# The running sum over the scan states moves from VectorE to GpSimd in the selective-scan stage of a two-layer transformer/Mamba block

## The chip, the cores and the metric

The kernel runs on 8 cores of one Trainium2 chip, one launch, all cores with the same program. Each core takes one of the 8 sequences of the batch. The metric is the device time in microseconds (us) of the slowest core. Engines are named as in the profile: PE is TensorE, DVE is VectorE, ACT is ScalarE, POOL is GpSimd, SP is SyncE (here only an issuer of DMAs; its rows are marked SPq).

## The reference, cut to what matters

Per sequence x is 2048 x 1024. Four blocks follow each other, each closed by a residual and a layernorm: attention with 16 heads, a mixture of 8 experts, a selective scan (the one that the change touches), and a ternary-weight MLP. The scan block:

```python
xz = x @ W_in                          # [L, 2*2048]
xp, z = jnp.split(xz, 2, axis=-1)
x_dbl = xp @ W_xproj                   # 64 + 16 + 16 columns
dlt, Bm, Cm = jnp.split(x_dbl, [64, 80], axis=-1)
delta = jnp.clip(softplus(dlt @ W_dt + b_dt), 0.001, 0.1)
A = -jnp.exp(A_log)                    # [2048, 16]
def step(h, inp):                      # scan over time, h: [2048, 16]
    x_t, dt_t, B_t, C_t = inp
    h = (1.0 + A*dt_t) * h + B_t * dt_t * x_t
    y_t = jnp.sum(C_t * h, axis=-1)    # the sum over the 16 states
y = (y + D * xp) * silu(z)
return y @ W_out
```

## The kernel before, in words

The program is written as five queues, one for each engine, filled in program order by a small helper, `Sched` (L34 to L92). `s.emit(engine, fn)` appends an instruction that increments the engine's semaphore when it is complete, and returns a token; `s.wait(engine, token)` appends a wait for that token to an engine's queue, unless that engine has waited for as much already. Each engine works through its own queue in order. Nothing is reordered: the order is the one of the Python loops.

The stages of the program run one after the other, with a barrier between them. The scan stage is the third. It cuts the 2048 time steps into 2 chunks of `TC` = 1024 and the 2048 channels into 8 groups of 256 (`NQ` = 8, `NDH` = 2 tiles of 128 partitions). A pair of chunk and group is called a quarter, so there are 16 of them. Data lie channel by partition, time along the free axis; a tile of a quarter is 128 x 2048 f32 (two channel tiles of 1024 steps side by side).

`consume(qi, nxt)` works on one quarter. It starts `y_ch` as D times xp (L1113) and makes dt times xp (`dxp_ch`, L1117). Then it loops over the 16 states `s_`, and every turn of the loop (called a step here; 16 x 16 = 256 in all) does this:

- SP loads the rows B and C of the next state, broadcast over the partitions, into `bcb`, which has two slots for B and two for C (`issue_bcast`). The load waits until the slot's last readers are done: `G['bc_rd'][slot]` and `G['bc_rd'][2 + slot]`.
- ACT makes `a_sl` = 1 + A dt, two instructions of 128 x 1024 (L1155), after the scans of the step before have read `a_sl`.
- DVE multiplies `dxp_ch` by B into `b_sl0` or `b_sl1`, by turns (L1163), waits for ACT, and runs the recurrence over time in place, two scan instructions (L1175). It copies the last column to `h_state` (L1182), multiplies by C in place (L1188), and adds the result to `y_ch` (L1195).

At the end of the quarter DVE multiplies `y_ch` by silu(z) (L1206) and casts it to bf16 (L1210); PE multiplies it with W_out (L1225) and DVE adds that to `ao_ch` (L1240, or L1247 with the layernorm in the last group of a chunk). Between the steps of one quarter, `HOOKS` puts the preparation of the next quarter into the queues: exponent, clip and logarithm for dt (L1030, L1039 on DVE after step 1, L1047), the products for xp (L1057, L1069) and z (L1084, L1097).

Three tokens carry the order around L1195. `acc_prev` makes each addition follow the one before, since all write `y_ch`. `G['ab1'][s_ % 2]` makes L1163 of step s+2 wait for the addition of step s, since it overwrites the same `b_sl`. `G['bc_rd'][2 + slot]` holds back the load of the next C row into the slot. In all of the kernel, GpSimd has no other work than four tiny memsets at its start.

Of the kernel before, what the change touches and what calls it, by code (L numbers as in the profile page):

```python
# [94 lines left out]
def build_program(stop_after=STOP_AFTER):  # L95
# [44 lines left out]
    s = Sched(nc, es)  # L140
# [613 lines left out]
    if stop_after not in ("x1", "x2"):  # L754
# [125 lines left out]
        for dc in range(16):  # L880
# [45 lines left out]
        G = dict(x2r_guard=[None, None], x2T_guard=None, dlt_guard=None,  # L926
                 bc_rd=[None, None, None, None], bcw_tok=None, pbig_guard=None,
                 xd_guard=None, wip_guard=None, wo_guard=None,
                 ao_guard=None, ao_par=[None, None], x3guards=[], prev_ln3=None,
                 dtp_rd_s=[None, None], dtp_rd_v=[None, None],  # L930
                 zs_rd=[None, None], y_guard=None, dxp_guard=None, xp_rd=None,
                 pbig_free=None, ab0=None, ab1=[None, None], hs_guard=None,
                 dltev={}, xdbl={})
        PQ = {}

        def dt2(qp):
            return dt_ch[:, qp * NDH * TC:(qp + 1) * NDH * TC]
# [166 lines left out]
        def consume(qi, nxt):  # L1104
# [19 lines left out]
            acc_prev = yv  # L1124
            bcast_tok = [None, None, None, None]

            def issue_bcast(s_):
                slot = s_ % 2
                s.wait("sync", G['bc_rd'][slot])
                s.wait("sync", G['bc_rd'][2 + slot])  # L1130
                s.wait("sync", G['bcw_tok'])
                bcast_tok[slot] = dma(
                    "sync", bcb[:, slot * TC:(slot + 1) * TC],
                    bc_scr[s_:s_ + 1, k * TC:(k + 1) * TC].partition_broadcast(128),
                    "bcr%d" % slot)
                bcast_tok[2 + slot] = dma(
                    "sync", bcb[:, (2 + slot) * TC:(3 + slot) * TC],
                    bc_scr[16 + s_:17 + s_, k * TC:(k + 1) * TC].partition_broadcast(128),
                    "bcc%d" % slot)
# [3 lines left out]
            for s_ in range(16):  # L1143
                slot = s_ % 2
                bld = bcast_tok[slot]
                cld = bcast_tok[2 + slot]
                if s_ < 15:
                    issue_bcast(s_ + 1)
                s.wait("scalar", G['ab0'])
                s.wait("scalar", PQ[qi]['dt_done'])  # L1150
                s.wait("scalar", a_done)
                amk = []
                for j in range(NDH):
                    dc = dh * NDH + j
                    amk.append(s.emit("scalar", lambda h, j=j, dc=dc, s_=s_, d=dt2(qp): h.activation(  # L1155
                        out=a_sl[:, j * TC:(j + 1) * TC], in_=d[:, j * TC:(j + 1) * TC],
                        func=AF.Copy, scale=A_all[:, dc * DS + s_: dc * DS + s_ + 1],
                        bias=1.0)))
                bs = b_sl0 if (s_ % 2 == 0) else b_sl1
                s.wait("vector", bld)  # L1160
                s.wait("vector", dxpv)
                s.wait("vector", G['ab1'][s_ % 2])
                bmk = s.emit("vector", lambda h, slot=slot, bs=bs: h.tensor_tensor(  # L1163
                    out=bs[:].rearrange("p (j t) -> p j t", t=TC),
                    in0=dxp_ch[:].rearrange("p (j t) -> p j t", t=TC),
                    in1=bcb[:, slot * TC:(slot + 1) * TC].unsqueeze(1)
                        .broadcast_to([128, NDH, TC]), op=ALU.mult))
                G['bc_rd'][slot] = bmk
                s.wait("vector", G['hs_guard'])
                s.wait("vector", amk[-1])  # L1170
                s.wait("vector", bmk)
                scn = []
                for j in range(NDH):
                    dc = dh * NDH + j
                    scn.append(s.emit("vector", lambda h, j=j, dc=dc, s_=s_, bs=bs: h.tensor_tensor_scan(  # L1175
                        out=bs[:, j * TC:(j + 1) * TC], data0=a_sl[:, j * TC:(j + 1) * TC],
                        data1=bs[:, j * TC:(j + 1) * TC],
                        initial=h_state[:, dc * DS + s_: dc * DS + s_ + 1],
                        op0=ALU.mult, op1=ALU.add)))
                G['ab0'] = scn[-1]  # L1180
                s.wait("vector", scn[-1])
                G['hs_guard'] = s.emit("vector", lambda h, dh=dh, s_=s_, bs=bs: h.tensor_copy(  # L1182
                    out=h_state[:].rearrange("p (d s) -> p d s", s=DS)[
                        :, dh * NDH:(dh + 1) * NDH, s_:s_ + 1],
                    in_=bs[:].rearrange("p (j t) -> p j t", t=TC)[:, :, TC - 1:TC]))
                s.wait("vector", cld)
                s.wait("vector", G['hs_guard'])
                cm = s.emit("vector", lambda h, slot=slot, bs=bs: h.tensor_tensor(  # L1188
                    out=bs[:].rearrange("p (j t) -> p j t", t=TC),
                    in0=bs[:].rearrange("p (j t) -> p j t", t=TC),  # L1190
                    in1=bcb[:, (2 + slot) * TC:(3 + slot) * TC].unsqueeze(1)
                        .broadcast_to([128, NDH, TC]), op=ALU.mult))
                s.wait("vector", acc_prev)
                s.wait("vector", cm)
                acc_prev = s.emit("vector", lambda h, bs=bs: h.tensor_tensor(  # L1195
                    out=y_ch[:], in0=y_ch[:], in1=bs[:], op=ALU.add))
                G['bc_rd'][2 + slot] = acc_prev
                G['ab1'][s_ % 2] = acc_prev
                if nxt is not None and s_ in HOOKS:
                    HOOKS[s_](nxt)  # L1200
# [81 lines left out]
        for qi in range(NQT):  # L1282
            if qi + 1 < NQT:
                if quarters[qi + 1][1] == 0:
                    chunk_stage(quarters[qi + 1][0], G['pbig_free'])
                produce_prescan(qi + 1)
                consume(qi, qi + 1)
            else:
                consume(qi, None)
# [574 lines left out]
```

How the kernel before makes its waits and increments, by code:

```python
            def wrapped(h, fn=fn, sem=sem, inc=inc):  # L56
                fn(h).then_inc(sem, inc)
# [12 lines left out]
    def wait(self, consumer, tok):  # L70
        if tok is None:
            return
        key, val = tok
        if val <= 0:
            return
        if self.last_wait[consumer].get(key, 0) >= val:
            return
        self.last_wait[consumer][key] = val
        sem = self.sems[key]
        self.q[consumer].append(lambda h, sem=sem, val=val: h.wait_ge(sem, val))
```

## Time and profile before

| what | value |
|---|---|
| median of 2 runs, slowest core | 9838.86 us (9791.11 and 9886.61) |
| the profiled execution, slowest core | 9895.26 us |
| its span on core 7, first to last instruction | 9893.7 us |
| spans of the 8 cores | 9758.7 to 9893.7 us |
| DVE busy in the span | 6244.6 us, 63% |
| PE busy in the span | 3577.8 us, 36% |
| ACT busy in the span | 1872.9 us, 19% |
| POOL busy in the span | 0.2 us |

The busy times are those of core 7, the slowest of the profiled execution. A share over the whole span mixes stages of different kind; the scan stage, roughly from 3255 to 6770 us, has to be read by itself.

### The profile page before, as it was taken

How to read it: one execution, taken by the hardware profiler on the slowest of the kernel's cores; microseconds unless marked ns; L12 is line 12 of the kernel's file. 1: busy time of each engine (PE TensorE's matmuls, PEld its weight loads, DVE VectorE, ACT ScalarE, POOL GpSimd, SP SyncE). 2: the span in 40 equal slices, each digit the busy share in tenths (PEclk: the TensorE clock that was granted, in tenths of full speed). 3: DMA queues.
4: the chain of work that ended last, by engine and by line, in shares of the span. 5: the costliest groups of instructions: out<-in, count | busy, mean ns of one | idle time of the engine just before them, and what ended most of it. 6: DMA issues, size and time to landing. Idle time of an engine off the chain costs nothing.

```text
span 9893.7 us, 48314 instructions; the slowest of 8 cores (9758.7 to 9893.7 us)
## 1 busy us (share of the span) xinstructions
PE 3577.8 (36%) x13683; PEld 1387.6 (14%) x13683; DVE 6244.6 (63%) x4796; ACT 1872.9 (19%) x2102; POOL 0.2 (0%) x4
## 2 busy tenths in 40 slices
PE   6666645999931111111211111100006653122222
PEld 3211112333311000000000000000002321001111
DVE  2455543222231799999779999997773432577776
ACT  0222321111111222222222222211102111111111
POOL 0000000000000000000000000000000000000000
PEclk9555556888865565555555555555557876555555
DMA  2000013111115222222222222222231111100000
GB/s 77 16 0 0 0 38 92 55 65 60 54 63 179 90 79 87 89 87 85 90 92 91 89 81 83 87 85 93 91 130 55 57 69 57 38 22 26 26 26 21
DMA packets 237112, 648.94 MB, mean 66 GB/s; under 512 B 31291, under 2 KB 97068, under 8 KB 230516
## 3 DMA queue, kind: packets, MB, share of 16 engines
q1 hardware_dynamic: 236852, 645.86, 19.6%
q8 instruction: 116, 1.90, 0.1%
q14 instruction: 144, 1.18, 0.0%
HBM read 582.58 MB, written 63.18 MB: 65 GB/s over the span
## 4 chain that ended last, share of the span: by engine, by line
DVE 49%; PE 26%; issue 10%; DMA 7%; ACT 6%; DVEq 1%; SPq 1%; ACTq 0%
DVE b_sl L1175 12%; DVE b_sl L1188 6%; DVE b_sl L1163 6%; DVE qd2B L1389 5%; PE p_hB L671 5%; PE p_eoB L702 5%; DVE ternB L1385 3%; PE p_gA L1571 2%; PE p_uA L1576 2%; DVE rb L443 2%; ACT attbuf L438 2%; DVE zbuf L432 2%; DVE qdD L1389 1%; PE p_mmA L332 1%; PE p_z L447 1%
## 5 line engine op out<-in xcount | busy, mean ns | idle before, releaser
L1175 DVE TENSOR_TENSOR_SCAN b_sl<-a_sl,h_state,b_sl 128x1024 f32<-128x1024 f32 x512 | 1175.6, 2337 | 43.4 <-ACT a_sl L1155 16.5
L1155 ACT ACTIVATE a_sl<-dt_ch,A_all 128x1024 f32<-128x1024 f32 x512 | 560.1, 1141 | 2301.4 <-DVE b_sl L1175 2291.4
L1225 PE MATMUL p_aoC<-wob,ybf 128*128 128x512 bf16 x512 | 167.9, 475 | 1897.8 <-DVE ybf L1210 1797.8
L1163 DVE TENSOR_TENSOR b_sl<-dxp_ch,bcb 128x2048 f32<-128x2048 f32 x256 | 584.8, 2284 | 73.0 <-DMA bcb<-bc_scr 71.6
L1188 DVE TENSOR_TENSOR b_sl<-b_sl,bcb 128x2048 f32<-128x2048 f32 x256 | 586.7, 2292 | 28.5 <-DVE h_state L1182 2.5
L1195 DVE TENSOR_TENSOR y_ch<-y_ch,b_sl 128x2048 f32<-128x2048 f32 x256 | 586.7, 2292 | 26.9 <-DVE b_sl L1188 0.5
L702 PE MATMUL p_eoB<-w2b,hTe 128*128 128x512 bf16 x2048 | 537.3, 410 | 0.0
L1084 PE MATMUL p_bigC<-x2Tc,wipz 128*128 128x512 bf16 x512 | 146.5, 457 | 1075.9 <-DMA wipz<-win_scr 1004.2
L432 DVE SCALAR_TENSOR_TENSOR zbuf<-c_alibi,p_z 128x1024 f32<-128x1024 f32 (+7 forms) x384 | 337.8, 907 | 307.6 <-PE p_z L415 156.5
L671 PE MATMUL p_hB<-xT_hold,w1b 128*128 128x512 bf16 x2048 | 499.2, 412 | 0.3 <-DVE w1b L644 0.3
L1735 PE MATMUL p_trB<-c_ident_bf,qbf2B 128*128 128x128 bf16 x512 | 74.9, 302 | 1048.6 <-DVE qbf2B L1723 877.9
L1389 DVE SCALAR_TENSOR_TENSOR qd2B<-ternB,qd2B 128x2048 f32<-128x2048 f32 x192 | 440.1, 2292 | 20.0
L438 ACT ACTIVATE attbuf<-zbuf 128x2048 bf16<-128x2048 f32 (+15 forms) x256 | 284.2, 1110 | 664.9 <-DVE zbuf L432 395.3
L716 DVE SCALAR_TENSOR_TENSOR moe_acc<-p_eoB,gw_all,moe_acc 128x1024 f32<-128x1024 f32 x112 | 143.2, 1283 | 391.0 <-PE p_eoB L702 363.1
L1225 PEld LDWEIGHTS p_aoC<-wob,ybf 128*128 128x128 bf16 x512 | 50.4, 112 | 2014.5 <-issue 1997.0
L415 PE MATMUL p_z<-qkT 64*128 64x512 bf16 (+3 forms) x640 | 276.3, 549 | 94.8 <-DVE attnoT L456 69.1
L391 PE MATMUL p_av<-attbuf,v_store 128*65 128x512 bf16 (+3 forms) x640 | 278.8, 559 | 86.3 <-ACT attbuf L438 83.8
L644 DVE CAST w1b<-wstgB 128x1024 bf16<-128x1024 f32 x64 | 42.2, 691 | 396.5 <-PE p_hB L671 352.6
L1586 DVE SCALAR_TENSOR_TENSOR gubA<-p_uA,fu_all,sgbA 128x512 bf16<-128x512 f32 x128 | 96.1, 751 | 276.4 <-ACT sgbA L1582 276.4
L1753 PE MATMUL p_dnB<-wdT,xq2T 128*128 128x512 bf16 x1024 | 258.3, 420 | 14.3 <-ACT xq2T L1742 14.3
L1571 PE MATMUL p_gA<-wgT,xqT 128*128 128x512 bf16 x1024 | 255.4, 395 | 7.2 <-ACT wuT L1555 7.2
L671 PEld LDWEIGHTS p_hB<-xT_hold,w1b 128*128 128x128 bf16 x2048 | 212.7, 104 | 282.7 <-issue 177.8
(197 smaller groups left out, 5627.4 us busy)
## 6 DMA issues: line engine op xcount, KB each, us to landing
bcb<-bc_scr SPq DMA_DIRECT2D x512, 512.0 KB, 4.6
wstgB<-W SPq DMA_DIRECT2D x128, 512.0 KB, 5.8
wstgC<-W_in SPq DMA_DIRECT2D x16, 1024.0 KB, 6.5
x2r<-x_scr SPq DMA_DIRECT2D x32, 512.0 KB, 4.0
wipz<-win_scr SPq DMA_DIRECT2D x256, 64.0 KB, 4.6
wrowD<-w_gate SPq DMA_DIRECT2D x32, 512.0 KB, 4.0
wrowD<-w_up SPq DMA_DIRECT2D x32, 512.0 KB, 4.0
wrowD<-w_down SPq DMA_DIRECT2D x8, 2048.0 KB, 9.2
```

The source lines that it names most:

```text
L432: zf_buf[ch] = s.emit("vector", lambda h, zb=zb, sl=slope, off=off, cw=cw: h.scalar_tensor_tensor(out=zb[:, off:off + cw], in0=alibi[:, of ...
L438: exp_sc[sc] = s.emit("scalar", lambda h, zb=zb, ab=ab: h.activation(out=ab, in_=zb, func=AF.Exp))
L671: mt = s.emit("tensor", lambda h, pz=pz, cc=cc, hc=hc, tb=tb: h.matmul(out=pz, lhsT=w1b[:, cc * DM + hc * 128: cc * DM + (hc + 1) * 128], ...
L702: mt = s.emit("tensor", lambda h, hc=hc, db=db, tch=tch, peo=peo: h.matmul(out=peo[:, db * 512:(db + 1) * 512], lhsT=hTe[:, hc * T + tch * ...
L1155: amk.append(s.emit("scalar", lambda h, j=j, dc=dc, s_=s_, d=dt2(qp): h.activation(out=a_sl[:, j * TC:(j + 1) * TC], in_=d[:, j * TC:(j + ...
L1163: bmk = s.emit("vector", lambda h, slot=slot, bs=bs: h.tensor_tensor(out=bs[:].rearrange("p (j t) -> p j t", t=TC), in0=dxp_ch[:].rearrang ...
L1175: scn.append(s.emit("vector", lambda h, j=j, dc=dc, s_=s_, bs=bs: h.tensor_tensor_scan(out=bs[:, j * TC:(j + 1) * TC], data0=a_sl[:, j * T ...
L1188: cm = s.emit("vector", lambda h, slot=slot, bs=bs: h.tensor_tensor(out=bs[:].rearrange("p (j t) -> p j t", t=TC), in0=bs[:].rearrange("p ...
L1195: acc_prev = s.emit("vector", lambda h, bs=bs: h.tensor_tensor(out=y_ch[:], in0=y_ch[:], in1=bs[:], op=ALU.add))
L1385: st = s.emit("vector", lambda h, srcd=srcd, k_=k_: h.tensor_scalar(out=stp_ap, in0=srcd, scalar1=float(k_) - 0.5, scalar2=float(k_), op0= ...
L1389: t = s.emit("vector", lambda h, srcd=srcd, k_=k_: h.scalar_tensor_tensor(out=d_ap, in0=stp_ap, scalar=-1.0, in1=srcd, op0=ALU.mult, op1=A ...
L1571: s.emit("tensor", lambda h, ic=ic, tch=tch, pg=pg, wgT=wgT: h.matmul(out=pg, lhsT=xqT[:, ic * T + tch * 128: ic * T + (tch + 1) * 128], r ...
```

## The change

The addition L1195 is issued on GpSimd instead of VectorE, with its two waits. The load of the next C row now waits for the multiplication L1188 alone, which is the last reader of the C slot. Two waits that follow from tokens change their engine without an edit: L1163 waits (from the third step of a quarter on) for GpSimd's addition of two steps ago, and L1206 waits for GpSimd's last addition of the quarter.

```diff
-                s.wait("vector", acc_prev)
-                s.wait("vector", cm)
-                acc_prev = s.emit("vector", lambda h, bs=bs: h.tensor_tensor(
+                s.wait("gpsimd", acc_prev)
+                s.wait("gpsimd", cm)
+                acc_prev = s.emit("gpsimd", lambda h, bs=bs: h.tensor_tensor(
                     out=y_ch[:], in0=y_ch[:], in1=bs[:], op=ALU.add))
-                G['bc_rd'][2 + slot] = acc_prev
+                G['bc_rd'][2 + slot] = cm
                 G['ab1'][s_ % 2] = acc_prev
```

On DVE, one step in the middle of the first quarter and the start of the next one, before:

```order
L1188 TENSOR_TENSOR b_sl<-b_sl,bcb 128x2048 [waits sem_bcc0,sem_vector]
L1195 TENSOR_TENSOR y_ch<-y_ch,b_sl 128x2048 [waits sem_vector]
L1163 TENSOR_TENSOR b_sl<-dxp_ch,bcb 128x2048 [waits sem_bcr1]
L1175 SCALAR_TENSOR_TENSOR b_sl<-a_sl,h_state,b_sl 128x1024 [waits sem_scalar,sem_vector]
L1175 SCALAR_TENSOR_TENSOR b_sl<-a_sl,h_state,b_sl 128x1024
L1182 COPY h_state<-b_sl 128x2 [waits sem_vector]
L1188 TENSOR_TENSOR b_sl<-b_sl,bcb 128x2048 [waits sem_bcc1,sem_vector]
L1195 TENSOR_TENSOR y_ch<-y_ch,b_sl 128x2048 [waits sem_vector]
L1206 TENSOR_TENSOR y_ch<-y_ch,zs_ch 128x2048 [waits sem_vector]
```

The same place on DVE, which is the last step of the quarter and what follows it, now:

```order
L1188 TENSOR_TENSOR b_sl<-b_sl,bcb 128x2048 [waits sem_bcc0,sem_vector]
L1163 TENSOR_TENSOR b_sl<-dxp_ch,bcb 128x2048 [waits sem_bcr1,sem_gpsimd]
L1175 SCALAR_TENSOR_TENSOR b_sl<-a_sl,h_state,b_sl 128x1024 [waits sem_scalar,sem_vector]
L1175 SCALAR_TENSOR_TENSOR b_sl<-a_sl,h_state,b_sl 128x1024
L1182 COPY h_state<-b_sl 128x2 [waits sem_vector]
L1188 TENSOR_TENSOR b_sl<-b_sl,bcb 128x2048 [waits sem_bcc1,sem_vector]
L1206 TENSOR_TENSOR y_ch<-y_ch,zs_ch 128x2048 [waits sem_gpsimd]
L1210 CAST ybf<-y_ch 128x2048 [waits sem_vector]
```

L1163 follows directly on L1188, and both it and L1206 name GpSimd's semaphore. On POOL, whose queue was empty in this stage before, three steps in a row now read:

```order
L1195 TENSOR_TENSOR y_ch<-y_ch,b_sl1 128x2048 [waits sem_gpsimd,sem_vector]
L1195 TENSOR_TENSOR y_ch<-y_ch,b_sl0 128x2048 [waits sem_gpsimd,sem_vector]
L1195 TENSOR_TENSOR y_ch<-y_ch,b_sl1 128x2048 [waits sem_gpsimd,sem_vector]
```

They alternate between the two `b_sl` buffers, and each waits for its predecessor on GpSimd and for L1188 on VectorE. The queue of ACT is the same as before; the order of SP's queue too.

## Rows read from the trace of the kernel before

**Rows 1.** Busy time by stage: before, in and after the scan stage
```profile
core 7: us, PE busy (x) PEld busy (x) DVE busy (x) ACT busy (x) POOL busy (x), PEclk, DMA share, GB/s
0.00:3255.00 3255.00, 2172.82 (x7585) 777.49 (x7586) 1134.84 (x1195) 627.20 (x773) 0.20 (x4) 0.69 0.16 54
3255.00:6770.00 3515.00, 465.96 (x1581) 171.23 (x1580) 3244.70 (x1804) 754.94 (x676) 0.00 (x0) 0.56 0.27 87
6770.00:9893.70 3123.70, 939.00 (x4520) 438.90 (x4518) 1865.10 (x1797) 490.71 (x654) 0.00 (x0) 0.61 0.16 54
```

**Rows 2.** DVE's groups by line, 3255 to 6770 us: busy, mean ns, idle before
```profile
L1175 DVE TENSOR_TENSOR_SCAN b_sl<-a_sl,h_state,b_sl 128x1024 f32<-128x1024 f32 x512 | 1175.6, 2337 | 43.4 <-ACT a_sl L1155 16.5 <-DVE b_sl L1163 0.5
L1195 DVE TENSOR_TENSOR y_ch<-y_ch,b_sl 128x2048 f32<-128x2048 f32 x256 | 586.7, 2292 | 26.9 <-DVE b_sl L1188 0.5
L1188 DVE TENSOR_TENSOR b_sl<-b_sl,bcb 128x2048 f32<-128x2048 f32 x256 | 586.7, 2292 | 28.5 <-DVE h_state L1182 2.5
L1163 DVE TENSOR_TENSOR b_sl<-dxp_ch,bcb 128x2048 f32<-128x2048 f32 x256 | 584.8, 2284 | 73.0 <-DMA bcb<-bc_scr 71.6
L1039 DVE TENSOR_SCALAR dt_ch<-dt_ch 128x2048 f32<-128x2048 f32 x15 | 18.3, 1219 | 0.0
```

**Rows 3.** Timeline of DVE over one step: start us, duration us, what
```profile
5336.31 0.17 DVE L1182 COPY h_state<-b_sl 128x2 f32<-128x2 f32 x1
5336.58 2.29 DVE L1188 TENSOR_TENSOR b_sl<-b_sl,bcb 128x2048 f32<-128x2048 f32 x1
5338.98 2.29 DVE L1195 TENSOR_TENSOR y_ch<-y_ch,b_sl 128x2048 f32<-128x2048 f32 x1
5341.19 2.28 DVE L1163 TENSOR_TENSOR b_sl<-dxp_ch,bcb 128x2048 f32<-128x2048 f32 x1
5343.57 4.59 DVE L1175 TENSOR_TENSOR_SCAN b_sl<-a_sl,h_state,b_sl 128x1024 f32<-128x1024 f32 x2
5348.27 0.17 DVE L1182 COPY h_state<-b_sl 128x2 f32<-128x2 f32 x1
5348.54 2.29 DVE L1188 TENSOR_TENSOR b_sl<-b_sl,bcb 128x2048 f32<-128x2048 f32 x1
```

**Rows 4.** Timeline of DVE at the end of a quarter
```profile
5480.12 2.29 DVE L1188 TENSOR_TENSOR b_sl<-b_sl,bcb 128x2048 f32<-128x2048 f32 x1
5482.51 2.29 DVE L1195 TENSOR_TENSOR y_ch<-y_ch,b_sl 128x2048 f32<-128x2048 f32 x1
5484.91 2.29 DVE L1206 TENSOR_TENSOR y_ch<-y_ch,zs_ch 128x2048 f32<-128x2048 f32 x1
```

**Rows 5.** Timeline of ACT around steps with other work, brackets: idle before
```profile
5348.26 2.19 ACT L1155 ACTIVATE a_sl<-dt_ch,A_all 128x1024 f32<-128x1024 f32 x2 [9.77 <-DVE b_sl L1175]
5350.35 1.85 ACT L1069 ACTIVATE xp_ch<-p_bigC 128x2048 f32<-128x2048 f32 x1
...
5386.35 1.28 ACT L1097 ACT_TABLE_LOAD   x1
5387.64 1.88 ACT L1097 ACTIVATE zs_ch<-p_bigC 128x2048 f32<-128x2048 f32 x1
```

**Rows 6.** SP's waits, 3255 to 6770 us: us in total, times, longest
```profile
SPq L80 <- DVE y_ch L1195: 2364.6, 250, 17.9
SPq L80 <- DVE b_sl L1163: 573.5, 223, 22.7
```

**Rows 7.** DMA issues of the whole span: KB each, us to landing
```profile
bcb<-bc_scr SPq DMA_DIRECT2D x512, 512.0 KB, 4.6
```

**Rows 8.** Line L1195: durations min/median/max, first and last start
```profile
L1195 DVE TENSOR_TENSOR y_ch<-y_ch,b_sl x256: 2291/2292/2293, 3273.3 to 6763.4; 128x2048 f32<-128x2048 f32 x128
```

**Rows 9.** All of POOL's instructions in the trace
```profile
0.49 0.10 POOL L96 MEMSET const-float32-0.0<- 128x1 f32 x1 [0.49 <-issue]
0.52 0.10 POOL L96 MEMSET const-float32-1.0<- 128x1 f32 x1
0.55 0.10 POOL L96 MEMSET const-bfloat16-1.0<- 128x1 bf16 x1
0.58 0.10 POOL L96 MEMSET const-uint8-127<- 128x1 uint8 x1
```

## The prediction, made before the changed kernel had run

> **What bounds the kernel now.** I read the busy time by stage first [rows 1]: in the scan stage, 3515 us of the span of 9893.7, DVE is busy for 3244.70 us (92%), PE for 466, ACT for 755, POOL for nothing. Nowhere else is one engine so close to the length of its stage, and only this stage holds the changed line. Next, DVE's groups by line there [rows 2]: four groups make up 2934 us, and L1195, the line that moves, is one of them: 256 instructions of 2292 ns, 586.7 us. The idle time before all four is 172 us together, of which 71.6 us is three waits for a DMA and 16.5 us waits for ACT. So DVE waits for almost nobody; its own queue sets the length.
>
> Then the timeline of one step [rows 3]. From one L1188 (5336.58) to the next (5348.54) are 11.96 us. What a line costs on the path is the distance between starts, since the short overlap of two unconnected instructions and the gap of about 0.10 us before a dependent one do not show in its duration. L1188 to L1195 is 2.40 us, L1195 to L1163 is 2.21 us, L1163 to the scans 2.38 us, the scans to the copy 4.70 us, the copy to L1188 0.27 us.
>
> **The change part by part.**
>
> *The addition leaves DVE.* L1163 needs nothing of the addition just before it (it writes the other b_sl), so it can follow L1188 as it follows L1195 now, after 2.21 us. What goes is the 2.40 us of the dependent pair, 2.39 as the mean of the pair in rows 3 and 4 (2.40 and 2.39). A bare step is then 11.96 - 2.39 = 9.57 us. That holds for 15 steps of each quarter, 240 in all: 240 x 2.39 = 573.6 us. In the 16th step the addition stays on the path: L1206 needs y_ch, and follows it now by 2.40 us after 2.29 us of work [rows 4]. There 16 x 2.29 = 36.6 us of DVE work go and GpSimd's come in. Off DVE, together: 610.2 us.
>
> *The addition on GpSimd.* The trace has no price: POOL has run four memsets of 128x1 [rows 9]. Call the duration D and bound it by rows. Low end: ACT moves 128x2048 f32 with one input in 1.85 us [rows 5]. High end: DVE's slowest line, the scan, takes 2.34 us for 1024 columns, so 4.68 for 2048; an engine that also takes its two operands one after the other would need twice that, 9.35. Value: twice DVE's own addition of 2.29 us [rows 8], D = 4.58, because DVE does a one-input pass over 128x2048 in 1.22 us (L1039) and a two-input one in 2.28 to 2.29 [rows 2]; a second operand costs a second pass even there, and I expect an engine programmed for general work to be no better than half of it.
> The Trainium skill has a price for just this instruction (GPSIMD Engine Reference, section 3.1): 4497 ns for a tensor_tensor add over 2048 f32 columns, against 2293 ns on VectorE. The latter is L1195's own duration to the ns; the former no row here can show. With it the sum below would be 21 us smaller.
>
> *Where D lies.* By the waits alone it lies beside DVE's work: the addition of step s must be done only when L1163 of step s+2 starts, some 9.5 us after L1188 of step s has ended. But while it runs, DVE is in a two-input instruction: of the bare 9.57 us, L1163, L1188 and the two scans take 2.28 + 2.29 + 4.59 = 9.16 us, and all of these read both operands from SBUF. The 1.22 us of the one-input L1039 against 2.29 says that DVE has two read paths and that a one-input f32 instruction uses both for one tensor; a two-input one has none to spare. If GpSimd's reads go through one of those paths and an instruction keeps the path until it ends, then the two engines exclude each other. The order would be: L1188 ends, L1163 starts at once since it waits for nothing, the addition is held; L1163 ends, the scans need its semaphore (0.10 us), the addition is first and takes D; then the scans. Every D stands in DVE's way, in all 256 steps. That is my forecast.
> The Trainium skill states this rule (SBUF — State Buffer, section "Who interferes with whom"): a VectorE instruction with two SBUF inputs contends with a GpSimd instruction that reads SBUF, whichever issues first has the shared interface for its whole instruction, and the other blocks. No row here shows it, as POOL never read anything. It is the rule that speaks against this change.
>
> Sum: 256 x 4.58 = 1172.5 us in, 610.2 us out: +562 us. The gap of 0.10 us before the scans exists already, so I add no hand-over. At D = 1.85 it would be 256 x 1.85 - 610 = -137 us; at 9.35, +1783 us.
>
> *The edits that follow.* The C row's load is released by L1188 instead of L1195. SP now spends 2364.6 us waiting for L1195 [rows 6], which only says that its loads are held until the slot is free; a load lands 4.6 us after issue [rows 7] and is read a step later, 9.57 us even if nothing interferes. Nothing either way; if that cover went, 256 times the missing part of 4.6 us would show before L1163. ACT: its queue is unchanged; a_sl takes 2.19 us [rows 5] from the last scan on, and DVE needs it after the copy, L1188 and L1163, 0.27 + 2.21 + 2.38 = 4.9 us later, instead of 7.3. The xp and z work (1.85 and 1.28 + 1.88 us) sits behind a_sl, and before the next a_sl there is still a step of at least 9.57 us. Nothing, unless such work were ahead of it. The added wait of L1163 on GpSimd holds DVE's whole queue, and ACT and SP behind it, but it is met two steps later; it costs something only if D exceeds about 9.4 us.
>
> **The numbers.** The profiled execution took 9895.26 us, its span and 1.6 us around it: 9895 + 562 = 10,457 us. It was 56 us (0.6%) above the median of the two runs, 9838.86; on the median the forecast is 9839 + 562 = 10,401, told as 10,400 us.
>
> **The rivals.**
>
> *No exclusion: the addition is hidden (faster).* 240 steps fall to 9.57 us, and only 16 additions show, each D instead of 2.29: -573.6 + 16 x 2.29 = -537 us, so 9,302 us. For it: ACT runs a_sl at the same time as L1188 and L1195, and the latter keeps to 2291 to 2293 ns in all 256 [rows 8], so one more reader of SBUF need not disturb DVE. Against it: ACT has never had to share with DVE here, and POOL was not tried. It decides from the point where D fits beside DVE: it holds for any D below 9.4 us. A half-way form gives the same: if only L1163 and L1188 exclude GpSimd and the scans (twice the time per column) do not, D = 4.58 fits under the scans' 4.59.
>
> *Sharing by turns (no change).* Both engines slow down by what the other reads, instruction by instruction. The scans leave half of a path free, 2.3 us of 4.59; of D = 4.58 another 2.3 us would be taken from DVE. A step is 9.57 + 2.3 = 11.87, 0.09 less than now: 240 x -0.09 + 16 x 2.29 = +15 us, so 9,854 us.
>
> *A slow GpSimd (slower still).* With exclusion and D = 5.55 it is 256 x 5.55 - 610 = +811 us, 10,650. Without exclusion, D above 9.4 makes GpSimd the bound; only a D near 12 us would lose time.
>
> **How the numbers follow.** Exclusion 0.76, hidden 0.17, by turns 0.07. Within exclusion, D below 3.15 us would stay within 2% (256 x 3.15 - 610 = 196 us); I give that 0.02 and a D above 5.55 us 0.03. Two per cent, 197 us, is about what a measurement of this kernel can tell from no change. So: slower by over 2% 0.74, within 2% 0.09, faster by over 2% 0.17. The likeliest case alone, D from 4.0 to 5.55, spans 10,250 to 10,650 us. The range that leaves out 2 in 10 reaches down to the case by turns and no further, 9,820 to 10,650 us; outside are the hidden case and the slow GpSimd.
>
> **What would show it.** In the profile after, POOL should show 256 instructions at L1195. Exclusion: a step of 9.57 + 4.58 = 14.15 us from L1188 to L1188; the scans' idle time or duration, or that of one of their neighbours, is longer by D in every step, with GpSimd in between; DVE's idle plus stretched time grows by about 1170 us while 587 us of work leave it; the scan stage is about 4080 us long. Hidden: a step of 9.6 us, DVE's durations unchanged, 4.7 us of idle time before L1206, a stage of about 2980 us. By turns: the durations of L1163, L1188 and the scans are all longer and the step stays near 12 us. The stages before 3255 us and after 6770 us keep their lengths in each case. The forecast is wrong if DVE's two-input instructions run at 2.29 us beside a running addition, or if D is far from 4.58 us.

## The result and the profile after

The changed kernel is slower: a median of 10,322.04 us (11 runs) against 9809.68 us for the kernel before (10 runs), a ratio of 1.0485, 95% interval 1.0438 to 1.0531. Some runs of every kernel are in a slower state, a few per cent longer, and the ratios, here and below, leave them out, while the medians are of all runs. On 9809.68 us the ratio is 476 us, between 430 and 521 (the medians are 512 apart). The forecast was 10,400 us and slower. The profiled execution after took 10,279.08 us, its slowest core (core 0) a span of 10,277.6 us.

Busy time by stage, after, in the columns of [rows 1]:

```profile
0.00:3200.00 3200.00, 2106.93 (x7583) 765.75 (x7583) 1135.37 (x1195) 626.62 (x773) 0.20 (x4) 0.71 0.16 55
3200.00:7145.00 3945.00, 466.31 (x1580) 171.68 (x1580) 3631.65 (x1548) 755.12 (x677) 1594.12 (x256) 0.55 0.27 78
7145.00:10277.60 3132.60, 936.57 (x4520) 437.85 (x4520) 1866.72 (x1798) 490.52 (x654) 0.00 (x0) 0.61 0.16 54
```

Against [rows 1] the scan stage has grown, and the others have not. 256 instructions have left DVE (1804 to 1548), and yet DVE's busy time in the stage has risen from 3244.70 to 3631.65 us. I measure the stage from the start of the first L1163 to the start of the last L1206 (or of the same two instructions, where an edit shifts the lines): 3497 to 3502 us on the eight cores before, 3931 to 3936 us after, +434 us on the two slowest cores (3502.2 and 3936.0). That is a ratio of 1.044 on 9809.68 by itself, inside the interval. The profiled pair differs by 384 us only, because the stages ahead of the scan took from 3138 to 3264 us on the eight cores before, and from 3136 to 3206 after, with the slowest core of before at the upper end. So the stage's length tells kernels apart better than a single total, and the experiments below are read by it.

The groups of the page, after:

```profile
L1195 POOL TENSOR_TENSOR y_ch<-y_ch,b_sl 128x2048 f32<-128x2048 f32 x256 | 1594.1, 6227 | 5547.5 <-DVE b_sl L1188 5547.5
L1175 DVE TENSOR_TENSOR_SCAN b_sl<-a_sl,h_state,b_sl 128x1024 f32<-128x1024 f32 x512 | 2085.4, 4112 | 43.7 <-ACT a_sl L1155 16.5
L1163 DVE TENSOR_TENSOR b_sl<-dxp_ch,bcb 128x2048 f32<-128x2048 f32 x256 | 649.6, 2537 | 67.7 <-DMA bcb<-bc_scr 66.3
L1188 DVE TENSOR_TENSOR b_sl<-b_sl,bcb 128x2048 f32<-128x2048 f32 x256 | 586.7, 2292 | 28.3 <-DVE h_state L1182 2.4
```

The idle time before each of DVE's lines is what it was in [rows 2], to within 6 us. What changed is the mean duration of the scans, 2337 to 4112 ns, and of L1163, 2284 to 2537 ns: 909.8 + 64.8 = 974.6 us more in the same instructions on the same data. L1188, beside which no addition runs, keeps its 2292 ns. Of the two scan instructions of a step only the first is ever stretched, in 225 steps of the trace; in the other 15 steps in which an addition runs beside DVE it is L1163. Their durations in ns, shortest, median and longest:

```profile
L1175 DVE TENSOR_TENSOR_SCAN b_sl<-a_sl,h_state,b_sl x512: 2318/2339/6414, 3208.8 to 7132.7; 128x1024 f32<-128x1024 f32 x171
L1163 DVE TENSOR_TENSOR b_sl<-dxp_ch,bcb x256: 2281/2284/6603, 3206.4 to 7124.0; 128x2048 f32<-128x2048 f32 x128
```

One step of both engines, the counterpart of [rows 3]:

```profile
5333.41 2.29 DVE L1188 TENSOR_TENSOR b_sl<-b_sl,bcb 128x2048 f32<-128x2048 f32 x1
5335.62 2.29 DVE L1163 TENSOR_TENSOR b_sl<-dxp_ch,bcb 128x2048 f32<-128x2048 f32 x1
5335.85 6.42 POOL L1195 TENSOR_TENSOR y_ch<-y_ch,b_sl 128x2048 f32<-128x2048 f32 x1 [7.21 <-DVE b_sl L1188]
5338.01 8.64 DVE L1175 TENSOR_TENSOR_SCAN b_sl<-a_sl,h_state,b_sl 128x1024 f32<-128x1024 f32 x2
5346.76 0.17 DVE L1182 COPY h_state<-b_sl 128x2 f32<-128x2 f32 x1
5347.03 2.29 DVE L1188 TENSOR_TENSOR b_sl<-b_sl,bcb 128x2048 f32<-128x2048 f32 x1
```

A step is 5347.03 - 5333.41 = 13.62 us, against 11.96. The scans take 8.64 us instead of 4.59, 4.05 more. The addition is recorded with 6.42 us; but its shortest of the 256, at the end of a quarter where DVE does nothing, is 4.49 us:

```profile
L1195 POOL TENSOR_TENSOR y_ch<-y_ch,b_sl x256: 4493/6410/6429, 3216.2 to 7137.8; 128x2048 f32<-128x2048 f32 x128
```

So both records hold waiting. The addition begins 0.23 us into L1163 and is held until that ends at 5337.91, then works until 5342.27; the scans begin in the record at 5338.01 but lose all but the last 0.21 us of that. The end of a quarter, beside [rows 4]:

```profile
5455.93 2.29 DVE L1188 TENSOR_TENSOR b_sl<-b_sl,bcb 128x2048 f32<-128x2048 f32 x1
5462.96 2.29 DVE L1206 TENSOR_TENSOR y_ch<-y_ch,zs_ch 128x2048 f32<-128x2048 f32 x1 [4.74 <-POOL y_ch L1195]
```

From L1188 to L1206 it is 7.03 us, against 4.79. The sum is closed by that: 240 x (13.62 - 11.96) = 398 us, 16 x (7.03 - 4.79) = 36 us, together the 434 us by which the stage grew. The 15 steps with the clip L1039 in them are longer than the typical one in both kernels (13.1 and 15.0 us at the first of them), but the 240 distances together do grow by 398 us in the trace.

### The profile page after: what moved, and what is told of

It reads as the page before. It is cut to its first block, busy times and chain, and to the rows that moved or that the text cites. A ratio compares the mean times of both kernels' runs of the same rounds, so it can differ in the third digit from the quotient of the medians.

```text
span 10277.6 us, 48798 instructions; the slowest of 8 cores (10211.1 to 10277.6 us)
## 1 busy us (share of the span) xinstructions
PE 3509.8 (34%) x13683; PEld 1375.3 (13%) x13683; DVE 6633.7 (65%) x4540; ACT 1872.3 (18%) x2102; POOL 1594.3 (16%) x260
## 4 chain that ended last, share of the span: by engine, by line
DVE 50%; PE 24%; ACT 11%; DMA 7%; issue 6%; POOL 1%; SPq 1%; DVEq 1%; ACTq 0%; POOLq 0%
DVE b_sl L1175 20%; DVE b_sl L1163 6%; DVE qd2B L1389 5%; ACT a_sl L1155 5%; PE p_hB L671 5%; PE p_eoB L702 4%; DVE ternB L1385 3%; PE p_gA L1571 2%; PE p_uA L1576 2%; DVE rb L443 2%; ACT attbuf L438 2%; DVE zbuf L432 2%; DVE qdD L1389 1%; PE p_mmA L332 1%; PE p_z L447 1%
## 5 line engine op out<-in xcount | busy, mean ns | idle before, releaser
L1195 POOL TENSOR_TENSOR y_ch<-y_ch,b_sl 128x2048 f32<-128x2048 f32 x256 | 1594.1, 6227 | 5547.5 <-DVE b_sl L1188 5547.5
L1175 DVE TENSOR_TENSOR_SCAN b_sl<-a_sl,h_state,b_sl 128x1024 f32<-128x1024 f32 x512 | 2085.4, 4112 | 43.7 <-ACT a_sl L1155 16.5
L1163 DVE TENSOR_TENSOR b_sl<-dxp_ch,bcb 128x2048 f32<-128x2048 f32 x256 | 649.6, 2537 | 67.7 <-DMA bcb<-bc_scr 66.3
L1188 DVE TENSOR_TENSOR b_sl<-b_sl,bcb 128x2048 f32<-128x2048 f32 x256 | 586.7, 2292 | 28.3 <-DVE h_state L1182 2.4
L702 PE MATMUL p_eoB<-w2b,hTe 128*128 128x512 bf16 x2048 | 516.5, 398 | 0.0
L671 PE MATMUL p_hB<-xT_hold,w1b 128*128 128x512 bf16 x2048 | 473.3, 397 | 0.5 <-DVE w1b L644 0.4
L1389 DVE SCALAR_TENSOR_TENSOR qd2B<-ternB,qd2B 128x2048 f32<-128x2048 f32 x192 | 440.1, 2292 | 20.0
L1385 DVE TENSOR_SCALAR ternB<-qd2B 128x2048 f32<-128x2048 f32 x192 | 235.6, 1227 | 21.1 <-DVE qd2B L1389 0.9
```

The source lines that it names most:

```text
L671: mt = s.emit("tensor", lambda h, pz=pz, cc=cc, hc=hc, tb=tb: h.matmul(out=pz, lhsT=w1b[:, cc * DM + hc * 128: cc * DM + (hc + 1) * 128], ...
L702: mt = s.emit("tensor", lambda h, hc=hc, db=db, tch=tch, peo=peo: h.matmul(out=peo[:, db * 512:(db + 1) * 512], lhsT=hTe[:, hc * T + tch * ...
L1195: acc_prev = s.emit("gpsimd", lambda h, bs=bs: h.tensor_tensor(out=y_ch[:], in0=y_ch[:], in1=bs[:], op=ALU.add))
L1385: st = s.emit("vector", lambda h, srcd=srcd, k_=k_: h.tensor_scalar(out=stp_ap, in0=srcd, scalar1=float(k_) - 0.5, scalar2=float(k_), op0= ...
L1389: t = s.emit("vector", lambda h, srcd=srcd, k_=k_: h.scalar_tensor_tensor(out=d_ap, in0=stp_ap, scalar=-1.0, in1=srcd, op0=ALU.mult, op1=A ...
```

## The experiments

Steps and stages are read in the profile of each kernel. PSUM is the memory that the matmuls write (p_bigC, p_aoC here); the other tiles lie in SBUF. In kernels with inserted lines the numbers shift: in those with a tile in PSUM the multiplication by B is L1165, the scans L1177, the multiplication by C L1190 (L1192 where the clip is moved too), the addition L1197 (L1199); with the clip moved in the changed kernel itself the last two are L1190 and L1197; in the kernel with the sum on TensorE the four are L1164, L1176, L1191 and L1201. The totals of one kernel scatter by over 1%, so of the kernels with one or two runs only the stages are used.

### GpSimd writes, and does not read

```diff
-                acc_prev = s.emit("gpsimd", lambda h, bs=bs: h.tensor_tensor(
-                    out=y_ch[:], in0=y_ch[:], in1=bs[:], op=ALU.add))
+                acc_prev = s.emit("gpsimd", lambda h, bs=bs: h.memset(y_ch[:], 0.0))
```

> Leaves out the sum over the states: in the place of each addition GpSimd only writes zeros over y_ch (a memset of 128x2048 f32), with the same waits. Exclusion over a read path (my theory): GpSimd reads nothing, so DVE's two-input instructions keep to 2.29 and 2.34 us and a step is 9.57 us; the stage shrinks by about 540 to 570 us against the kernel before (3500 us from the first L1163 to the last L1206). Rival, any GpSimd instruction on SBUF excludes DVE: the scans or L1163 are stretched by the memset's duration in every step, and a step is 9.57 us plus that duration.

A step of DVE and the memset beside it:

```profile
5381.91 2.29 DVE L1163 TENSOR_TENSOR b_sl<-dxp_ch,bcb 128x2048 f32<-128x2048 f32 x1
5384.30 4.59 DVE L1175 TENSOR_TENSOR_SCAN b_sl<-a_sl,h_state,b_sl 128x1024 f32<-128x1024 f32 x2
5389.00 0.17 DVE L1182 COPY h_state<-b_sl 128x2 f32<-128x2 f32 x1
5389.27 2.29 DVE L1188 TENSOR_TENSOR b_sl<-b_sl,bcb 128x2048 f32<-128x2048 f32 x1
5391.48 2.28 DVE L1163 TENSOR_TENSOR b_sl<-dxp_ch,bcb 128x2048 f32<-128x2048 f32 x1
```
```profile
5382.12 1.80 POOL L1195 MEMSET y_ch<- 128x2048 f32 x1 [7.94 <-DVE b_sl L1188]
```

The memset lies wholly inside L1163, which keeps to 2.29 us; the step is 5391.48 - 5381.91 = 9.57 us to the hundredth, the stage 2915 to 2920 us. An instruction on GpSimd that only writes costs these DVE instructions nothing. The rival (any GpSimd instruction excludes DVE) falls for them; the clip L1039 is another case, in the last section.

### GpSimd reads one input

```diff
-                acc_prev = s.emit("gpsimd", lambda h, bs=bs: h.tensor_tensor(
-                    out=y_ch[:], in0=y_ch[:], in1=bs[:], op=ALU.add))
+                acc_prev = s.emit("gpsimd", lambda h, bs=bs: h.tensor_copy(
+                    out=y_ch[:], in_=bs[:]))
```

> Leaves out the sum over the states: GpSimd copies b_sl to y_ch (one input of 128x2048 f32) in the place of each addition. Theory (exclusion by the read path, held for the whole instruction): the copy blocks the scans too, for its own duration; if GpSimd's time is one pass for each operand, that is about half of the 4.05 us of the addition, so a step is about 11.6 us. Rival, only a two-input GpSimd instruction excludes: a step of 9.57 us.

```profile
5392.67 2.28 DVE L1163 TENSOR_TENSOR b_sl<-dxp_ch,bcb 128x2048 f32<-128x2048 f32 x1
5395.06 6.03 DVE L1175 TENSOR_TENSOR_SCAN b_sl<-a_sl,h_state,b_sl 128x1024 f32<-128x1024 f32 x2
```
```profile
5392.88 3.82 POOL L1195 COPY y_ch<-b_sl 128x2048 f32<-128x2048 f32 x1 [7.18 <-DVE b_sl L1188]
```

The copy is held by L1163 like the addition, and stretches the scans to 6.03 us, by 1.44 us; a step of 11.01 us, a stage of 3263 to 3270 us. One read is enough for the exclusion. The size was off: I had expected half of 4.05 us, and the copy costs 1.44, about a third. Its shortest duration, at the end of a quarter, says why:

```profile
L1195 POOL COPY y_ch<-b_sl x256: 1893/3823/3827, 3162.2 to 6420.4; 128x2048 f32<-128x2048 f32 x128
```

Alone it takes 1.89 us and not half of 4.49. What arrives in the scans is 0.45 us less than that, as it is 0.44 us less with the addition (4.05 of 4.49).

### GpSimd does half of the addition

```diff
+                acc_prev = s.emit("gpsimd", lambda h, bs=bs: h.tensor_tensor(
+                    out=y_ch[:, TC:2 * TC], in0=y_ch[:, TC:2 * TC],
+                    in1=bs[:, TC:2 * TC], op=ALU.add))
+                s.wait("vector", cm)
+                accv = s.emit("vector", lambda h, bs=bs: h.tensor_tensor(
+                    out=y_ch[:, 0:TC], in0=y_ch[:, 0:TC], in1=bs[:, 0:TC], op=ALU.add))
...
+            s.wait("vector", accv)
```

> The addition is split: GpSimd adds the second 1024 columns, DVE the first 1024 itself (1.22 us). Theory: exclusion costs in proportion to the columns, so GpSimd's half stretches DVE by 2.0 to 2.3 us and DVE's own half adds 1.2 to 1.3 us to the bare 9.57 us: a step of 12.8 to 13.2 us, a stage of 3700 to 3800 us. Rival, a fixed cost for each hand-over between the engines makes up most of the 4.05 us: a step of nearly 9.57 + 1.3 + 4 = 14.9 us.

```profile
5387.34 2.29 DVE L1188 TENSOR_TENSOR b_sl<-b_sl,bcb 128x2048 f32<-128x2048 f32 x1
5389.74 1.23 DVE L1199 TENSOR_TENSOR y_ch<-y_ch,b_sl 128x1024 f32<-128x1024 f32 x1
5390.88 4.43 DVE L1163 TENSOR_TENSOR b_sl<-dxp_ch,bcb 128x2048 f32<-128x2048 f32 x1
5395.42 4.59 DVE L1175 TENSOR_TENSOR_SCAN b_sl<-a_sl,h_state,b_sl 128x1024 f32<-128x1024 f32 x2
```
```profile
5389.78 3.38 POOL L1195 TENSOR_TENSOR y_ch<-y_ch,b_sl 128x1024 f32<-128x1024 f32 x1 [9.65 <-DVE b_sl L1188]
```

A step is 13.04 us, the stage 3775 to 3777 us. Half the columns stretch L1163 by 4.43 - 2.28 = 2.15 us. The whole addition stretches the scans by 4.05, but where it stretches L1163, after the clip (rows further down), it is 6.60 - 2.28 = 4.32 us, and 2.15 is half of that. So the cost goes with the columns, and a fixed hand-over between the engines is no visible part of it. Here it is L1163 that is stretched and the scans that are not: the addition was waiting behind DVE's own half (L1199) and was next when that ended.

### dxp_ch in PSUM

```diff
-        dxp_ch = SC2("dxp_ch", [128, NDH * TC], F32)
...
+        dxp_ch = p_ao2
...
+            s.wait("vector", G['ao_par'][0])
+            s.wait("vector", G['ao_par'][1])
```

> As the changed kernel, but dxp_ch lies in PSUM (in the tile p_aoC, which is free during the steps), so that L1163 reads only one operand from SBUF. Theory (a DVE instruction excludes GpSimd only through its second SBUF operand): the addition now runs beside L1163 from its issue on (about 4.5 us instead of 6.41), and only the rest of it, 1.9 to 2.3 us, stretches the scans; a step of 11.5 to 11.9 us instead of 13.62. Rival, the exclusion does not depend on where DVE's operand lies: the addition still takes 6.41 us and the step stays 13.6 us.

```profile
5390.59 2.28 DVE L1165 TENSOR_TENSOR b_sl<-p_aoC,bcb 128x2048 f32<-128x2048 f32 x1
5392.97 6.73 DVE L1177 TENSOR_TENSOR_SCAN b_sl<-a_sl,h_state,b_sl 128x1024 f32<-128x1024 f32 x2
```
```profile
5390.81 4.50 POOL L1197 TENSOR_TENSOR y_ch<-y_ch,b_sl 128x2048 f32<-128x2048 f32 x1 [7.20 <-DVE b_sl L1190]
```

Now the addition takes 4.50 us, as when it is alone, though it starts inside the multiplication by B and that one keeps its 2.28 us. Only the part that reaches into the scans stretches them, by 2.14 us. The step is 11.70 us (5388.38 to 5400.08 from one L1190 to the next), the stage 3472 to 3480 us, some 24 below the kernel before. With one of its two operands out of SBUF, L1165 no longer excludes the addition; the next kernel tries the same on the scans.

### a_sl in PSUM, with the addition on GpSimd and, as a control, on DVE

```diff
-        a_sl = SC2("a_sl", [128, NDH * TC], F32)
...
+        a_sl = p_ao2
...
+                    if s_ == 0:
+                        s.wait("scalar", G['ao_par'][j])
```

The first kernel has this on top of the changed kernel, the control on top of the kernel before.

> As the changed kernel, but a_sl lies in PSUM (in p_aoC), so the scans read one operand from SBUF and one from PSUM. Theory: the addition is still held for the 2.16 us of L1163, then runs beside the scans (4.3 us under 4.59 us) without stretching them: a step of 9.6 us, the stage 520 to 560 us shorter than in the kernel before, some 9,270 to 9,300 us in all (ratio about 0.945). Rival, exclusion whatever the operand's place: step 13.6 us, ratio 1.05. Rival, sharing: the scans are partly stretched.

> Control for the run before it: a_sl in PSUM, but the addition on DVE as in the kernel before. Theory: the place of a_sl alone changes nothing, a step of 11.96 us and a stage within 20 us of the 3500 us of before; what the other run gains is then the addition's overlap. Rival, reading a_sl from PSUM changes the scans' own duration (2.34 us): visible here as another mean.

The first kernel's step on both engines:

```profile
5388.95 2.29 DVE L1165 TENSOR_TENSOR b_sl<-dxp_ch,bcb 128x2048 f32<-128x2048 f32 x1
5391.34 4.59 DVE L1177 TENSOR_TENSOR_SCAN b_sl<-p_aoC,h_state,b_sl 128x1024 f32<-128x1024 f32 x2
5396.03 0.17 DVE L1184 COPY h_state<-b_sl 128x2 f32<-128x2 f32 x1
5396.31 2.29 DVE L1190 TENSOR_TENSOR b_sl<-b_sl,bcb 128x2048 f32<-128x2048 f32 x1
5398.52 2.29 DVE L1165 TENSOR_TENSOR b_sl<-dxp_ch,bcb 128x2048 f32<-128x2048 f32 x1
```
```profile
5389.18 6.41 POOL L1197 TENSOR_TENSOR y_ch<-y_ch,b_sl 128x2048 f32<-128x2048 f32 x1 [3.16 <-DVE b_sl L1190]
```

The addition has the same 6.41 us as in the changed kernel: held by the multiplication, then working. But the scans beside it keep to 4.59 us, and the step is 9.57 us. With one buffer moved, the changed kernel turns from slower to faster: 9353.59 us (5 runs) against 9834.88 (7), ratio 0.9522 (0.945 to 0.9595), stage 3024 to 3029 us. The control shows that the place alone does nothing: its scans take 2337 ns, its stage 3496 to 3503 us.

The gain fell short of the 520 to 560 us expected in the stage: 3499 to 3026 is 473. The missing 65 us are in one group:

```profile
L1165 DVE TENSOR_TENSOR b_sl<-dxp_ch,bcb 128x2048 f32<-128x2048 f32 x256 | 650.0, 2539 | 69.2 <-DMA bcb<-bc_scr 67.9
```

This is the same stretch of L1163 as in the changed kernel, once in each quarter but the last: 15 x 4.32 = 65 us. (The first expectation of the next section counts 16 times 4.1 us.) There its rows read:

```profile
5502.01 1.22 DVE L1039 TENSOR_SCALAR dt_ch<-dt_ch 128x2048 f32<-128x2048 f32 x1
5502.24 5.36 POOL L1195 TENSOR_TENSOR y_ch<-y_ch,b_sl 128x2048 f32<-128x2048 f32 x1 [7.20 <-DVE b_sl L1188]
5503.15 6.60 DVE L1163 TENSOR_TENSOR b_sl<-dxp_ch,bcb 128x2048 f32<-128x2048 f32 x1
```

After step 1 the clip L1039 stands between L1188 and L1163. The addition is issued during the clip, is next when it ends, and L1163 waits for it.

### The clip moved ahead of the multiplication by C

```diff
+                if nxt is not None and s_ == 1:
+                    emit_clip(nxt)
                 s.wait("vector", cld)
                 s.wait("vector", G['hs_guard'])
                 cm = s.emit("vector", lambda h, slot=slot, bs=bs: h.tensor_tensor(
...
-                if nxt is not None and s_ in HOOKS:
+                if nxt is not None and s_ in HOOKS and s_ != 1:
```

Once with a_sl in PSUM, once in the changed kernel as it is.

> a_sl in PSUM with the addition on GpSimd, and the clip of dt (L1039) moved from behind L1188 of step 1 to ahead of it. With a_sl in PSUM the stage came out at 3026 us, 473 below the kernel before, where 538 was expected; the missing 65 us are 16 times 4.1 us on the multiplication by B that follows the clip, where the addition had been issued during the clip and so was first. Theory (whoever is first keeps the path): with the clip moved, the multiplication by B is first in every step, the addition is held for 2.16 us and then runs beside the scans; the stage falls by 60 to 65 us to about 2963 us. Rival, the multiplication after the clip is stretched for another reason (the logarithm on ACT, a DMA): it stays at a mean of 2539 ns and the stage at 3026 us.

> The changed kernel itself with the clip moved in the same way. Theory: here scans and multiplication both exclude GpSimd, so being first only decides which of them is stretched; L1163's mean falls from 2537 to 2284 ns, the scans' mean rises by 127 ns (65 us over 512), and the stage stays at 3933 us within 10 us. Rival, the order itself costs: the stage changes by more than 20 us.

With a_sl in PSUM, the multiplication falls back to 2285 ns and the stage to 2953 to 2958 us, 70 less. In the changed kernel itself L1163 falls to 2284 ns too, but the scans rise from 4112 to 4230 ns, and the stage is 3922 to 3928 us, only 9 less:

```profile
L1175 DVE TENSOR_TENSOR_SCAN b_sl<-a_sl,h_state,b_sl 128x1024 f32<-128x1024 f32 x512 | 2145.8, 4230 | 44.3 <-ACT a_sl L1155 17.0 <-DVE b_sl L1163 0.9
L1163 DVE TENSOR_TENSOR b_sl<-dxp_ch,bcb 128x2048 f32<-128x2048 f32 x256 | 584.7, 2284 | 68.5 <-DMA bcb<-bc_scr 67.1
```

Who is first decides which instruction is stretched. It changes the sum by little unless one of them does not exclude GpSimd. The first of these two kernels was run again, for its total:

> The kernel with a_sl in PSUM and the clip moved, once more, for its time as a whole: its stage was 2956 us, 543 below the kernel before, and the stages around it are the same. Expected by that: 9809 - 543 = 9,266 us, a ratio of 0.945 (0.94 to 0.95). Rival, the stages around it give something back: a ratio above 0.955.

It came to 9324.67 us (6 runs) against 9833.95 (11), ratio 0.9485 (0.9428 to 0.9543), inside the expected 0.94 to 0.95; its stage is 2954 to 2958 us.

### The token alone

```diff
-                G['bc_rd'][2 + slot] = acc_prev
+                G['bc_rd'][2 + slot] = cm
```

> The addition stays on DVE; only the token for the C slot's load is L1188 instead of L1195. Theory: no effect, a step of 11.96 us and a stage of 3500 us. Rival, that token alone costs or gains by moving the loads against each other: the idle time before L1163 or L1188 changes from 73 and 28 us.

The step is 11.96 us, the stage 3498 to 3505 us, the idle time before L1163 66.7 and before L1188 28.5 us. The token does nothing.

### The sum over the states on TensorE

```diff
+                cb = cbf0 if (s_ % 2 == 0) else cbf1
+                cm = s.emit("vector", lambda h, slot=slot, bs=bs, cb=cb: h.tensor_tensor(
+                    out=cb[:].rearrange("p (j t) -> p j t", t=TC),
...
+                for n4 in range(4):
+                    acc_prev = s.emit("tensor", lambda h, n4=n4, cb=cb, s_=s_: h.matmul(
+                        out=p_ao2[:, n4 * 512:(n4 + 1) * 512], lhsT=ident_bf[:],
+                        rhs=cb[:, n4 * 512:(n4 + 1) * 512],
+                        start=(s_ == 0), stop=(s_ == 15)), inc=(1 if n4 == 3 else 0))
...
+            yadd = s.emit("vector", lambda h: h.tensor_tensor(
+                out=y_ch[:], in0=p_ao2[:], in1=y_ch[:], op=ALU.add))
```

The multiplication by B no longer waits for the addition of two steps ago, since the matmuls read a tile of their own; the multiplication by C waits for them instead.

> The sum over the states is made on TensorE: L1188 writes its product in bf16 (so the terms of the sum are rounded to bf16), and four matmuls of 128x512 with the identity add it up in p_aoC over the 16 steps; DVE adds the result to D xp once a quarter. Expected from the rows: four matmuls of about 0.48 us beside DVE's 9.57 us, nothing shared with DVE; a step of 9.6 us, 16 extra additions of 2.4 us less 16 times 2.3 us, the stage about 570 us shorter than before, some 9,250 to 9,290 us in all (ratio about 0.943). Rival, TensorE's queue is late because the xp and z products stand ahead of the sum in it: idle time of DVE before L1188 of 5 us or more in two or three steps a quarter, which gives back 100 us or more.

```profile
5386.88 2.28 DVE L1164 TENSOR_TENSOR b_sl<-dxp_ch,bcb 128x2048 f32<-128x2048 f32 x1
5387.11 1.86 PE L1201 MATMUL p_aoC<-cbf,c_ident_bf 128*128 128x512 bf16 x4 [7.77 <-DVE cbf L1191]
5389.27 4.59 DVE L1176 TENSOR_TENSOR_SCAN b_sl<-a_sl,h_state,b_sl 128x1024 f32<-128x1024 f32 x2
```

Four matmuls take 1.86 us beside DVE and stretch nothing. The step is 9.64 us, the stage 2973 to 2980 us, and the kernel 9287.53 us (4 runs) against 9834.88 (7), ratio 0.9433 (0.9359 to 0.9507). The rival did not come: DVE's idle time before the multiplication by C is 43.8 us in all, and before the addition of the quarter's sum 33.9 us. The stage is 525 us shorter than before, not 570: those 33.9 us, in which DVE waits for the last matmuls of a quarter, were not in the expectation, nor were the 0.07 us by which a step exceeds 9.57. The intervals of this ratio and of 0.9485 overlap; by the stage alone, the kernel with a_sl in PSUM and the clip moved is some 20 us ahead.

## Why the prediction was right, and where it was off

**What bounds the kernel.** Right. DVE's queue sets the stage before and after; each kernel's stage follows from DVE's step, and the idle time before its lines moved by less than 6 us.

**The addition leaves DVE: a bare step of 9.57 us.** Right to the hundredth, in the run where GpSimd only writes and in the one with a_sl in PSUM.

**The addition on GpSimd stands in DVE's way whole.** Right, and shown: the scans keep their time when GpSimd does not read, and when one of their own operands comes from PSUM; the multiplication by B likewise. The order forecast (L1163 first, the addition next, then the scans) is that of 15 pairs in 16; after the clip it is reversed. The rule of the Trainium skill (SBUF — State Buffer, "Who interferes with whom") agrees with these runs in both of its halves, the two SBUF inputs on DVE and the read on GpSimd.

**D = 4.58 us, the term that was mis-sized.** The addition alone takes 4.49 us, so twice DVE's row was near. The 4497 ns of the Trainium skill (GPSIMD Engine Reference, section 3.1) is what the trace shows, 4493 ns at the least. (L1195 on DVE has 2291 to 2293 ns, median 2292, so the prediction's "to the ns" is one ns too strict.) But I charged the whole duration to the path, and 4.05 us of it arrive there: 0.13 us of it lie before L1163's end (from there to the addition's end it is 4.36 us, not 4.49; what the engine does in them no run shows), 0.10 us is the gap ahead of the scans that is there anyway, and the scans go on 0.21 us before the addition's record ends. 4.58 - 4.05 = 0.53 us in 240 steps is 127 us, the difference between 562 and 434 in the stage but for 1 us. At the end of a quarter, with nothing to exclude, the forecast of 2.29 us more was met with 2.24.

**The total.** 10,322 us was measured for 10,400 us. As a change it is 476 us where 562 was forecast, 86 less. Of the 476 us (430 to 521) by the ratio the stage accounts for 434; the rest is within the interval and I have not located it.

**The edits that follow cost nothing.** Right: the token by its own run, ACT and SP by the idle times before DVE's lines.

**The rivals.** Hidden: would have needed a read that excludes nobody. Sharing by turns: the step would be near 12 us and both multiplications longer; it is 13.62, and of the DVE instructions one waits while the others, the second scan of the step too, keep their time. My half-way form of the hidden case, that the scans would not exclude GpSimd, is false for two SBUF operands and true once one lies in PSUM. The point that I made for the hidden case misread the rows: a_sl (5348.26, 2.19 us [rows 5]) ends 0.49 us before L1195 starts at 5350.94. It runs beside L1188 alone, which keeps to 2291 to 2293 ns as well, so the point stands on that line.

## What to carry to other kernels

Before work is moved from DVE to GpSimd, count the operands that DVE reads from SBUF in the instructions beside which it would run. Where they are two (or one f32 tensor in a fast pass, as the clip with 1.22 us for 128x2048), a reading GpSimd instruction was serial with them in these runs, and pays only if it costs the path less than what DVE saves: here 4.05 against 2.39 us. With one operand of the scans in PSUM, of 537 us that a hidden addition would gain, the stage gained 473, and 543 with the clip moved too; with the sum on TensorE 525. Contention of this kind shows as a longer duration of unchanged instructions, not as a wait: compare durations before idle times.

## What the hardware did that I had not expected

The one-input clip L1039 (128x2048 f32, 1.22 us) holds the addition as well: issued at 5502.24, 0.99 us before the clip ends, it takes 5.36 us instead of 4.49. The Trainium skill (SBUF — State Buffer, "Who interferes with whom") counts tensor_scalar among the instructions that can take the shared ports, and this row agrees. The clip holds even the memset, which only writes and which the two-input L1163 lets pass; in the kernel with the memset:

```profile
5547.96 1.22 DVE L1039 TENSOR_SCALAR dt_ch<-dt_ch 128x2048 f32<-128x2048 f32 x1
5548.16 2.76 POOL L1195 MEMSET y_ch<- 128x2048 f32 x1 [7.76 <-DVE b_sl L1188]
```

It takes 2.76 us instead of 1.80 in each of the 15 steps with a clip. The other way round the clip waits too: where GpSimd does half of the addition, the clip takes 3.36 us instead of 1.22 in 14 of the 15 steps that have one.

```profile
L1039 DVE TENSOR_SCALAR dt_ch<-dt_ch x16: 1214/3363/3366, 3107.2 to 6502.9; 128x2048 f32<-128x2048 f32 x16
```

A held instruction is recorded from its issue, in both engines: 6.41 us for 4.49 us of addition, 6.60 us for 2.28 us of L1163. DVE's busy time in the stage rose by 387 us while 587 us of its work had left.

GpSimd's one-input copy takes 1.89 us alone and its two-input addition 4.49 us over the same 2048 columns, more than twice. Whether the second operand or the other operation makes the difference, no run separates.

The scan with a_sl in PSUM takes 2337 ns, the same as with all of it in SBUF.
